# Target attention on one core: the last round's keys load ahead of eight value tiles, VectorE spreads four tiles, TensorE runs one loop

**Trace summary.** The page is one execution under the profiler, slowest core; times in us unless marked ns, Lnnn a source line. Parts: engine busy times, 40 slices in busy tenths (PEclk is TensorE's granted clock), DMA queues, the critical chain, the costliest instruction groups (busy, mean ns, idle before and its releaser), DMA issues.

```text
span 516.5 us, 15467 instructions
## 1 busy us (share of the span) xinstructions
PE 244.4 (47%) x6745; PEld 217.9 (42%) x6745; DVE 394.3 (76%) x125; ACT 79.7 (15%) x296; POOL 317.6 (61%) x101
## 2 busy tenths in 40 slices
PE   2115445546354443645345356434635544374545
PEld 1105335445344433544344345424534443364435
DVE  1979698977798777788777789777779877778950
ACT  1030020202012020210203021020201202020021
POOL 1609649493858748395683849558385874838551
PEclk9975658567765767667576765656666566666658
DMA  9999999999999999999999999999999999999970
GB/s 354 416 429 432 416 404 429 432 428 423 430 430 434 430 427 423 428 432 434 429 430 423 428 428 435 432 424 433 422 428 430 438 424 432 420 429 429 424 289 6
DMA packets 17435, 212.63 MB, mean 412 GB/s; under 512 B 4080, under 2 KB 4240, under 8 KB 5264
## 3 DMA queue, kind: packets, MB, share of 16 engines
q1 hardware_dynamic: 14912, 211.77, 96.5%
q10 hardware_dynamic: 2512, 0.69, 0.6%
HBM read 211.93 MB, written 0.52 MB: 411 GB/s over the span
## 4 chain that ended last, share of the span: by engine, by line
DMA 50%; DVE 33%; POOL 6%; issue 5%; PE 2%; POOLq 1%; ACT 1%; SPq 1%; DVEq 0%
DMA key<-in_r_item_keys 50%; DVE dots L248 20%; DVE key L243 13%; POOL spread L190 4%; POOL key L180 2%; PE cross L463 1%; POOLq L49 1%; PE placed_ps L443 1%; DVE scores L254 0%; SPq L145 0%; ACT exps_sb L317 0%; SPq L131 0%; PE mixed_ps L472 0%; DVEq L242 0%; DVE shift L257 0%
## 5 line engine op out<-in xcount | busy, mean ns | idle before, releaser
L463 PE MATMUL cross<-value,spread 128*32 128x64 f32 x6400 | 157.4, 280 | 176.8 <-issue 91.3
L180 POOL TENSOR_TENSOR key<-key,query_sb 128x1920 f32<-128x1920 f32 x32 | 136.6, 4268 | 168.3 <-DMA key<-in_r_item_keys 158.3
L243 DVE TENSOR_TENSOR key<-key,query 128x4480 f32<-128x4480 f32 x32 | 154.3, 4820 | 97.4 <-DMA key<-in_r_item_keys 88.3
L463 PEld LDWEIGHTS cross<-value,spread 128*32 128x32 f32 x6400 | 148.2, 152 | 189.1 <-issue 167.0
L248 DVE TENSOR_REDUCE dots<-key 128x100 f32<-128x6400 f32 x32 | 218.2, 6820 | 3.3 <-POOL key L180 2.3
L190 POOL TENSOR_TENSOR spread<-weights,own 128x1600 f32<-128x1600 f32 x62 | 180.8, 2938 | 19.4 <-ACT weights L327 19.4
L443 PE MATMUL placed_ps<-exps_sb,place 128*128 128x200 f32 x128 | 48.2, 557 | 58.5 <-ACT exps_sb L317 58.5
L443 PEld LDWEIGHTS placed_ps<-exps_sb,place 128*128 128x128 f32 x128 | 39.6, 327 | 60.8 <-ACT exps_sb L317 60.8
L334 ACT COPY crossed<-cross 128x64 f32<-128x64 f32 x64 | 13.6, 213 | 310.6 <-PE cross L463 310.6
L317 ACT ACTIVATE exps_sb<-scores,shift 32x200 f32<-32x200 f32 x64 | 29.4, 459 | 30.9 <-DVE shift L257 29.7
L472 PE MATMUL mixed_ps<-fold,crossed 128*64 128x32 f32 x128 | 21.4, 253 | 1.1
(11 more groups left out here) (30 smaller groups left out, 38.6 us busy)
## 6 DMA issues: line engine op xcount, KB each, us to landing
value<-in_r_item_values SPq DMA_DIRECT2D x63, 1600.0 KB, 21.9
key<-in_r_item_keys SPq DMA_DIRECT2D x31, 3200.0 KB, 18.7
key<-in_r_item_keys SPq DMA_DIRECT2D x4, 800.0 KB, 7.1
mask_raw<-in_r_mask SPq DMA_DIRECT2D x1, 1600.0 KB, 19.8
value<-in_r_item_values SPq DMA_DIRECT2D x1, 768.0 KB, 11.0
out<-out_sb ACTq DMA_DIRECT2D x16, 32.0 KB, 10.6
value<-in_r_item_values SPq DMA_DIRECT2D x1, 512.0 KB, 11.6
target_sb<-in_r_target_key SPq DMA_DIRECT2D x1, 384.0 KB, 19.6
```

The source lines that it names most:

```text
L180: nc.gpsimd.tensor_tensor(key_sb[c][:, 0:PI, :], key_sb[c][:, 0:PI, :], query_sb[:, :].unsqueeze(1).to_broadcast([P, PI, D]), ALU.mult).th ...
L243: nc.vector.tensor_tensor(key_sb[c][:, PI:, :], key_sb[c][:, PI:, :], query[:, 0:D].unsqueeze(1).to_broadcast([P, CI - PI, D]), ALU.mult). ...
L463: last = nc.tensor.matmul(cross[t % 2][q:q + TB, 0:D], spread[:, t, i, :], value_sb[t][:, i * D:(i + 1) * D], start=(i < COLS), stop=(i >= ...
```

**Timings so far.**

| what | before |
|---|---|
| median of 3 runs | 518.84 us (517.48 to 518.86) |
| the profiled execution's own time | 518.64 us |
| its span, first to last instruction | 516.5 us |
| busy: TensorE matmul, weight load | 244.4 us, 217.9 us |
| busy: VectorE, ScalarE, GpSimd | 394.3 us, 79.7 us, 317.6 us |
| moved | 212.63 MB, mean 412 GB/s |
| mean granted TensorE clock | 0.662 |

**Reference program.**

```python
q = target_key @ W_target.T
k = jnp.einsum('bld,ed->ble', item_keys, W_item)
v = jnp.einsum('bld,ed->ble', item_values, W_value)
scores = jnp.einsum('bd,bld->bl', q, k) / scaler          # scaler = sqrt(64)
scores = scores + -100000000.0 * (1.0 - mask)
w = jax.nn.softmax(scores, axis=1)
y = jnp.einsum('bl,bld->bd', w, v)                        # B, L, D = 2048, 200, 64
```

**Patch.** Of the last three rounds, the loads come in another order: the last round's two key chunks are issued ahead of the eight value tiles of the last two rounds. GpSimd multiplies the last round's keys before it spreads the weights of the round before the last, and VectorE spreads all four tiles of the last round. In the last two rounds ScalarE makes the next round's exponentials ahead of the copy of cross products of tile 3. TensorE has one loop over all 16 rounds instead of a loop over 14 and two bodies written out; for this, tile 3 waits on three semaphores in every round, the spreads have a semaphore for each tile, and the two surplus query products of the last rounds get their semaphore counts from VectorE and ScalarE.

```diff
--- before.py
+++ after.py
@@ -96,7 +96,9 @@
         keys_in = [sem(f"keys_in{c}") for c in range(CHUNKS)]
         values_in = [sem(f"values_in{t}") for t in range(RT)]
         key_pieces_in = sem("key_pieces_in")
-        value_pieces_in = [sem(f"value_pieces_in{n}") for n in range(len(VALUE_PIECES))]
+
+
+        rest_in = [sem(f"rest_in{n}") for n in range(1, len(VALUE_PIECES))]
         mask_in, weights_in, wv_in, target_in, target_rest_in = (
             sem("mask_in"), sem("weights_in"), sem("wv_in"), sem("target_in"), sem("target_rest_in"))
         values_asked = sem("values_asked")
@@ -111,7 +113,7 @@
         multiplied, first_multiplied, summed = sem("multiplied"), sem("first_multiplied"), sem("summed")
         masked, shift_ready = sem("masked"), sem("shift_ready")
         exps_ready, placed = sem("exps_ready"), sem("placed")
-        spread_ready, vector_spread = sem("spread_ready"), sem("vector_spread")
+        spread_ready = [sem(f"spread_ready{t}") for t in range(RT)]
         recip_ready = sem("recip_ready")
         cross_ready, picked = sem("cross_ready"), sem("picked")
         out_ready, out_stored = sem("out_ready"), sem("out_stored")
@@ -140,6 +142,10 @@
             def load_values(r, t, first):
                 free_values(r, t, first)
                 sp.dma_start(value_sb[t][:, :], values_v[r, t * TB:(t + 1) * TB, :, :]).then_inc(values_in[t], 16)
+                if t == RT - 1:
+
+                    for rest in rest_in:
+                        sp.sem_inc(rest, 16)
 
             for i0, i1 in KEY_PIECES:
                 sp.dma_start(key_sb[0][:, i0:i1, :].rearrange("p i d -> p (i d)"),
@@ -154,18 +160,32 @@
             load_values(0, 2, True)
             load_values(0, 3, True)
             load_keys(1, 1, False)
-            with sp.Fori(1, ROUNDS - 1) as r:
-                for c in range(CHUNKS):
-                    load_keys(r + 1, c, False)
-                    load_values(r, 2 * c, False)
-                    load_values(r, 2 * c + 1, False)
+            with sp.Fori(1, ROUNDS - 3) as r:
+                load_keys(r + 1, 0, False)
+                load_values(r, 0, False)
+                load_values(r, 1, False)
+                load_keys(r + 1, 1, False)
+                load_values(r, 2, False)
+                load_values(r, 3, False)
+
             last = ROUNDS - 1
+            load_keys(last - 1, 0, False)
+            load_values(last - 2, 0, False)
+            load_values(last - 2, 1, False)
+            load_keys(last - 1, 1, False)
+            load_keys(last, 0, False)
+            load_values(last - 2, 2, False)
+            load_values(last - 2, 3, False)
+            load_keys(last, 1, False)
+            for t in range(RT):
+                load_values(last - 1, t, False)
             for t in range(RT - 1):
                 load_values(last, t, False)
             free_values(last, RT - 1, False)
+            pieces_in = [values_in[RT - 1]] + rest_in
             for n, (i0, i1) in enumerate(VALUE_PIECES):
                 sp.dma_start(value_sb[RT - 1][:, i0 * D:i1 * D],
-                             values_v[last, (RT - 1) * TB:, :, i0 * D:i1 * D]).then_inc(value_pieces_in[n], 16)
+                             values_v[last, (RT - 1) * TB:, :, i0 * D:i1 * D]).then_inc(pieces_in[n], 16)
 
         @block.gpsimd
         def _(pool):
@@ -189,7 +209,7 @@
                     pool.wait_ge(cross_ready, RT * (r - 1) + t + 1)
                 nc.gpsimd.tensor_tensor(
                     spread[:, t, :, :], weights[:, t, :].unsqueeze(2).to_broadcast([P, LI, TB]),
-                    own[:, :].unsqueeze(1).to_broadcast([P, LI, TB]), ALU.mult).then_inc(spread_ready, 1)
+                    own[:, :].unsqueeze(1).to_broadcast([P, LI, TB]), ALU.mult).then_inc(spread_ready[t], 1)
 
             def body(r, first):
                 pool.wait_ge(keys_in[0], 16 * (r + 1))
@@ -206,11 +226,15 @@
             multiply(0, 1)
             pool.wait_ge(own_ready, 1)
             body(0, True)
-            with pool.Fori(1, ROUNDS - 1) as r:
+            with pool.Fori(1, ROUNDS - 2) as r:
                 body(r, False)
 
-            spread_weights(ROUNDS - 1, 0, False)
-            spread_weights(ROUNDS - 1, 1, False)
+            pool.wait_ge(keys_in[0], 16 * (ROUNDS - 1))
+            multiply(ROUNDS - 1, 0)
+            pool.wait_ge(keys_in[1], 16 * ROUNDS)
+            multiply(ROUNDS - 1, 1)
+            for t in range(RT):
+                spread_weights(ROUNDS - 2, t, False)
 
         @block.vector
         def _(dve):
@@ -270,13 +294,15 @@
                 dve.wait_ge(keys_in[1], 16 * (r + 1))
                 chunk(r, 1)
                 softmax(r)
+
+            nc.vector.memset(credit[:, 0:1], 0.0).then_inc(multiplied, CHUNKS)
             invert(ROUNDS - 1)
-            for t in (2, 3):
+            for t in range(RT):
                 dve.wait_ge(weights_ready, ROUNDS + 1)
                 dve.wait_ge(cross_ready, RT * (ROUNDS - 2) + t + 1)
                 nc.vector.tensor_tensor(
                     spread[:, t, :, :], weights[:, t, :].unsqueeze(2).to_broadcast([P, LI, TB]),
-                    own[:, :].unsqueeze(1).to_broadcast([P, LI, TB]), ALU.mult).then_inc(vector_spread, 1)
+                    own[:, :].unsqueeze(1).to_broadcast([P, LI, TB]), ALU.mult).then_inc(spread_ready[t], 1)
 
         @block.scalar
         def _(act):
@@ -323,7 +349,8 @@
                 act.wait_ge(placed, r + 1)
 
                 if not first:
-                    act.wait_ge(spread_ready, RT * r)
+                    for t in range(RT):
+                        act.wait_ge(spread_ready[t], r)
                 nc.scalar.copy(weights[:, :, :].rearrange("p t i -> p (t i)"),
                                placed_ps[:, 0:RT * LI]).then_inc(weights_ready, 1)
 
@@ -352,7 +379,7 @@
                     return mask_raw[:, r, :]
                 return mask_raw[:, bass.ds(r, 1), :].rearrange("p r x -> p (r x)")
 
-            def body(r, first, left):
+            def body(r, first, left, early):
                 evacuate(r, 0, first)
                 if left == 2:
                     stage_target(r + 2, target_t[:, bass.ds((r + 2) * P, P)], False)
@@ -360,9 +387,11 @@
                 evacuate(r, 2, first)
                 if left == 2:
                     copy_query(r + 2, False)
+                if early:
+                    exps(r + 1, False)
                 evacuate(r, 3, first)
                 copy_mixed(r)
-                if left:
+                if left and not early:
                     exps(r + 1, False)
                 store_out(r, first)
                 if left:
@@ -389,11 +418,15 @@
             exps(0, True)
             copy_weights(0, True)
             cast_mask(1, raw_mask(1), False)
-            body(0, True, 2)
-            with act.Fori(1, ROUNDS - 2) as r:
-                body(r, False, 2)
-            body(ROUNDS - 2, False, 1)
-            body(ROUNDS - 1, False, 0)
+            body(0, True, 2, False)
+            with act.Fori(1, ROUNDS - 3) as r:
+                body(r, False, 2, False)
+
+            body(ROUNDS - 3, False, 2, True)
+
+            act.sem_inc(target_staged, 2)
+            body(ROUNDS - 2, False, 1, True)
+            body(ROUNDS - 1, False, 0, False)
             act.wait_ge(out_stored, 16 * ROUNDS)
 
         @block.tensor
@@ -445,19 +478,14 @@
                                             stop=(x == PARTS - 1))
                 last.then_inc(placed, 1)
 
-            def cross_products(r, t, last_round):
+            def cross_products(r, t):
                 n = RT * r + t
-                if last_round and t >= 2:
-                    pe.wait_ge(vector_spread, t - 1)
-                else:
-                    pe.wait_ge(spread_ready, n + 1)
-                pieces = VALUE_PIECES if last_round and t == RT - 1 else [(0, LI)]
-                if len(pieces) == 1:
-                    pe.wait_ge(values_in[t], 16 * (r + 1))
+                pe.wait_ge(spread_ready[t], r + 1)
+                pe.wait_ge(values_in[t], 16 * (r + 1))
                 pe.wait_ge(cross_copied, n + 1)
-                for k, (i0, i1) in enumerate(pieces):
-                    if len(pieces) > 1:
-                        pe.wait_ge(value_pieces_in[k], 16)
+                for k, (i0, i1) in enumerate(VALUE_PIECES if t == RT - 1 else [(0, LI)]):
+                    if k:
+                        pe.wait_ge(rest_in[k - 1], 16 * (r + 1))
                     for i in range(i0, i1):
                         q = i % COLS * TB
                         last = nc.tensor.matmul(cross[t % 2][q:q + TB, 0:D], spread[:, t, i, :],
@@ -477,26 +505,20 @@
                 pe.wait_ge(mixed_copied, r + 2)
                 nc.tensor.matmul(out_ps[:, 0:D], mixed[:, :], wv_t[:, :], start=True, stop=True).then_inc(out_ready, 1)
 
-            def body(r, left):
+            with pe.Fori(0, ROUNDS) as r:
                 place_weights(r)
```

(20 more changed lines are left out.)

**Effect.** Change in run time: -1.6%.

| kernel | time | ratio to before, 95% interval |
|---|---|---|
| before | 518.38 us | |
| changed | 510.50 us (509.25 to 512.63) | 0.9844 (0.9816 to 0.9872) |

The change made the kernel 1.6% faster. The profiled execution took 511.66 us.

A forecast was written before the change was run, and what follows sets the result against it. Transfers bound the kernel to about 500 us, then a compute chain: VectorE's spreads until 503.1, tile 3's products 1.65 to 3, the end 3.7, a span of 508.5 to 510, plus 2.1 as time. Forecast 511.5 us, range 507.5 to 516.0.

The forecast's parts named there:

- the place of the gain: Behind the last round's weights: VectorE alone spreads four tiles in 7.4 us, until 503.1, where two engines needed 8.94.
- VectorE's mean of 3.1 us a tile: Last round's spreads: read as time shared with GpSimd; alone, VectorE would take about 1.8 us a tile.
- The last weights, forecast 1.4 us earlier: Last round's weights, by the steady round's durations: at about 495.7 us instead of 497.1.
- two things that would hold them back: Query behind tile 2's cross products two rounds earlier; placement behind the cross products of the round before; no separate sizes.
- some 23 us of transfers: Load order in the last rounds: the last keys move forward by this much, with no bytes saved.
- The loop, 1.1 us: TensorE's last cross products: without written-out bodies the one gap of 1.13 us should be gone.
- The end: Behind VectorE's last spread at 503.1 us: tile 3's products take 1.65 to 3 us, the rest of the span 3.7.
- The other side: VectorE's own pace is 3.1 us, four tiles 12.5 us, weights some 4 us later: about 520 us; chance of slower 0.07.
- a lack of queued transfers: Queue waiting for sums before issuing value tiles runs dry; this or lack of GpSimd brings weights some 4 us later.

**Why the prediction was right in the sum and wrong in three of its steps.**

**The main cause.** The kernel became faster because the last round's spreads, which stand between the last weights and the end, no longer run on GpSimd and VectorE at once. Put alone into the kernel before, VectorE's four spreads took the time from 518.5 to 513.5 us (ratio 0.9915); taken out of the changed kernel, they took it from 510.5 back to 516.6 us (ratio 0.9963). With each combination of the other two parts that was measured they brought 0.9 to 1.2%. Counted in steps from the kernel before, they brought 5.0 us, TensorE's one loop 0.9 us more (513.5 to 512.6 us, within overlapping intervals), and the new order of the last rounds 2.1 us more (to 510.5 us). The prediction had this as the place of the gain: four tiles in 7.4 us by VectorE alone; measured were 7.03, against 8.94 for two tiles on each engine. It read VectorE's mean of 3.1 us a tile as time shared with GpSimd, and that was right. The spreads by tile show it outright, first of the kernel before, then of the changed one (line, engine, operation, count: least, median and greatest ns):

```profile
L190 POOL TENSOR_TENSOR spread<-weights,own x62: 2870/2885/4517, 43.8 to 501.6; 128x1600 f32<-128x1600 f32 x62
L277 DVE TENSOR_TENSOR spread<-weights,own x2: 1825/3162/4500, 497.1 to 498.8; 128x1600 f32<-128x1600 f32 x2
```

```profile
L303 DVE TENSOR_TENSOR spread<-weights,own x4: 1815/1818/1825, 495.0 to 500.2; 128x1600 f32<-128x1600 f32 x4
```

No VectorE spread took 3.1 us before: one took 1.83 us, as alone, and the other 4.50. These durations fit two engines that take turns, a whole instruction each: 1.83 + 2.89 + 1.83 + 2.89 = 9.4 us, somewhat above the 8.94 measured. The Trainium skill says in "SBUF — State Buffer" (SBUF: two separate sides) that a VectorE instruction with two SBUF inputs and a GpSimd instruction that reads SBUF hold their common ports exclusively, for the whole instruction; these durations agree.

**The last weights, forecast 1.4 us earlier.** The prediction had them at 495.7 us instead of 497.1; VectorE starts on them at 495.0. It named two things that would hold them back. The first was there: the last keys came 8.1 us earlier, but VectorE started on them 3.6 us earlier, because the last round's query came only at 463.3 us. The second, the cross products of the round before, came in another form: they were done at 488.3 us, but their projection waited for ScalarE's copy of tile 3, made at 490.03 us behind the exponentials, and the placement stood behind that projection and started only 2.0 us earlier. The same part of the prediction said that the last keys move forward by some 23 us of transfers. That step is wrong by a factor of three: each of the last two key chunks changes places with two value tiles only, and the measured difference is 8.1 us. The number of 23 us didn't enter the sum, which was made from the durations of the chain.

**The loop, 1.1 us.** The prediction counted one gap of 1.13 us in the last cross products as all that the loop would save. In the old order of the loads, with VectorE's spreads, it saved about that (513.5 us with TensorE's last two rounds written out, 512.6 us with one loop). In the new order this term was mis-sized most: with the last two rounds written out again the changed kernel took 518.2 us instead of 510.5, so that the loop decides on the whole gain there. The written-out bodies make TensorE pause at fixed places in the code, for up to 3.4 us. Before, two of the pauses (1.84 and 1.10 us) fell into the round before the last and cost next to nothing, since TensorE was through with that round's cross products (490.4 us) before VectorE's maximum was there (491.3 us). With the new order that maximum comes 3.6 us earlier, the round before the last becomes critical, and pauses of 1.84 and 3.44 us in it delay the last weights by 3.9 us. So the new order alone makes the kernel slower (523.5 against 519.3 us), and with the loop it is worth about 0.4%. The sum came out because the prediction took the weights' time from rounds of the loop, which have no such pauses.

**The end.** The prediction let VectorE's last spread, at 503.1 us, set the end. It ended at 502.05, but TensorE's own products had become the limit by then: from their start at 497.07 us they run without a wait for a spread, the first two tiles in 4.72 us with the granted clock at 0.50 from 498 to 501 us, until 505.8. From the last spread to the last product that is 3.7 us, where the prediction had 1.65 to 3; that the last spread ended 1.05 us sooner than forecast made up for it. That the two errors nearly cancel is luck.

**The other side.** The prediction's way to no gain was that 3.1 us might be VectorE's own pace and that a lack of queued transfers might delay the weights. The spreads at 1.82 us refute the first, and the DMA share of 0.99 from 490 to 500 us, beside a start of the spreads at 495.0, the second. The way to no gain at all that really lay open was another one, the pauses of written-out code (518.2 us).

**What to carry to other kernels.**

When a tail waits for a few elementwise products, look at the least and greatest duration of one kind of instruction, not only at its mean: two engines that take turns show as one short and one long, and then one engine alone can be faster than both. Before work is moved earlier, ask which waits off the path sit in the stretch that becomes critical; here TensorE's pauses in written-out code had been hidden until then, and turned the new load order's gain of 0.4% into a loss of 0.7%. So parts of a change are best tried in combination, and not only one by one.

**What the runs showed of the hardware.**

The pauses of TensorE in the last two rounds lie at fixed distances in its code. In the kernel before, the records on both sides of the first are:

```profile
470.77 4.13 PE L463 MATMUL cross<-value,spread 128*32 128x64 f32 x136 [4.72 <-POOL spread L190]
...
476.74 1.10 PE L463 MATMUL cross<-value,spread 128*32 128x64 f32 x64 [1.84 <-issue]
```

With the new order alone, or with the changed kernel's last two rounds written out, the first pause comes after 137 matmul records of the cross products of the first body behind the loop, the next after 63 + 2 + 62 = 127 more, with as many weight loads. Seven packets of 16 KB in the queue of instruction loads go with them (ten in the span instead of three), three where only the very last round is written out (six), and the one loop over all rounds has neither. In the five kernels with written-out rounds, TensorE resumes from each of 15 such pauses 2.2 to 2.8 us after one of these packets starts, whether the DMA engines are full (a packet at 488.0 us, products again at 490.33) or idle (507.3 and 509.72 us, both in the changed kernel with the last two rounds written out). That ties the pauses to the instruction loads. The Trainium skill says in "Runtime: NRT & Kernel Launch" (Instruction fetch mechanics) that instructions are fetched in blocks of 256; 127 matmuls and 127 weight loads with the waits between them agree. The same section calls the cost of crossing a block mostly hidden and says that kernels prefer full unrolling; here the crossings behind a loop cost up to 3.4 us, and the loop was the faster form. The pauses that began while the value tiles were still arriving took up to 3.4 us, those behind them at most 1.4 us. As the time from a packet to the products is the same in both, what differs is how late the packet starts; that the transfers hold it up is a reading of these rows and was not tried by itself.
